# Attention: the loops over the middle head pairs written out on three engines

## What was changed

Five loops, run by the engines, become Python loops, which write the body out once for each pair, with constants in place of register values. GpSimd's loop stays.

```diff
@@ ScalarE
-            with act.Fori(0, ALL_PAIRS - 1) as p:
+            for p in range(ALL_PAIRS - 1):
@@ VectorE
             pair(0, False, 0, FIRST)
-            with dve.Fori(1, PAIRS - 1) as p:
+            for p in range(1, PAIRS - 1):
                 pair(p, False, 0, MIDDLE)
             pair(PAIRS - 1, False, 0, BRIDGE)
             pair(PAIRS, True, 0, MIDDLE)
-            with dve.Fori(PAIRS + 1, ALL_PAIRS - 1) as p:
+            for p in range(PAIRS + 1, ALL_PAIRS - 1):
                 pair(p, True, 1, MIDDLE)
             pair(ALL_PAIRS - 1, True, 1, LAST)
@@ TensorE
             pair(0, False, FIRST)
-            with pe.Fori(1, PAIRS - 1) as p:
+            for p in range(1, PAIRS - 1):
                 pair(p, False, MIDDLE)
             pair(PAIRS - 1, False, BRIDGE)
-            with pe.Fori(PAIRS, ALL_PAIRS - 1) as p:
+            for p in range(PAIRS, ALL_PAIRS - 1):
                 pair(p, True, MIDDLE)
             pair(ALL_PAIRS - 1, True, LAST)
```

## The computation

```python
q, k, v = (_split_heads(x @ W + b, 16) for W, b in ((Wq, bq), (Wk, bk), (Wv, bv)))
pattern = jnp.einsum('bhid,bhjd->bhij', k, q) / 8        # 2048 x 2048 for each head
prob = jax.nn.softmax(pattern, axis=-2)
out = jnp.einsum('bhis,bhid->bhsd', prob, v)
x = x + ga * (concat_heads(out) @ Wo + bo)
# then: layer norm, two layers of window attention and MLP, one more residual
```

## Baseline

| | before |
|---|---|
| median of 3 runs | 4878.4 us |
| profiled execution, its own time | 4882.99 us |
| its span | 4881.1 us |
| mean granted TensorE clock | 0.971 |
| TensorE matmuls busy | 4565.5 us (94%), x21552 |
| VectorE busy | 3426.1 us (70%) |
| ScalarE busy | 2212.1 us (45%) |
| GpSimd busy | 2728.9 us (56%) |
| instructions in the trace | 65202 |
| instruction queues q8 and q14 | 191 packets, 3.13 MB and 171 packets, 1.40 MB |

### Its profile

The page is one execution under the profiler, slowest core; times in us unless marked ns, Lnnn a source line. Parts: engine busy times, 40 slices in busy tenths (PEclk is TensorE's granted clock), DMA queues, the critical chain, the costliest instruction groups (busy, mean ns, idle before and its releaser), DMA issues.

```text
span 4881.1 us, 65202 instructions
## 1 busy us (share of the span) xinstructions
PE 4565.5 (94%) x21552; PEld 2792.1 (57%) x21552; DVE 3426.1 (70%) x4564; ACT 2212.1 (45%) x3535; POOL 2728.9 (56%) x1172
## 2 busy tenths in 40 slices
PE   7999999999999999999999999858999897999898
PEld 5555555555555555555555555426766675777576
DVE  7887878778788788787787787565555454666354
ACT  5444444444444444444444444325665343656442
POOL 3655656566556665675666565606666223666322
PEclk9999999999999999999999999979999998999898
DMA  2000000000000000000000000010000100000001
GB/s 65 1 5 5 2 6 1 6 6 1 6 5 2 5 1 6 6 1 6 5 2 6 5 2 2 1 56 1 1 1 1 36 1 18 1 1 1 1 0 35
DMA packets 56826, 37.55 MB, mean 8 GB/s; under 512 B 32572, under 2 KB 55056, under 8 KB 56464
## 3 DMA queue, kind: packets, MB, share of 16 engines
q1 hardware_dynamic: 56464, 33.02, 2.3%
HBM read 28.54 MB, written 4.19 MB: 7 GB/s over the span
## 4 chain that ended last, share of the span: by engine, by line
POOL 48%; issue 26%; PE 13%; DVE 7%; ACT 4%; POOLq 1%; DMA 0%; DVEq 0%; SPq 0%; ACTq 0%
POOL accp L708 36%; PE psum L1705 4%; POOL lp L730 4%; PE psum L1580 3%; POOL accp L704 3%; POOL rnorm L720 2%; POOL qk_u L725 2%; DVE ssq L1180 1%; ACT lp L894 1%; PE psum L1626 1%; ACT qk_sq L878 1%; PE psum L1718 1%; DVE qk_w L1192 1%; DVE lneg L1206 1%; PE psum L411 1%
## 5 line engine op out<-in xcount | busy, mean ns | idle before, releaser
L708 POOL TENSOR_TENSOR accp<-accp,prob 128x1024 f32<-128x1024 f32 x640 | 1618.9, 2530 | 684.3 <-ACT prob L848 651.9
L848 ACT ACTIVATE prob<-psum 128x1024 f32<-128x1024 f32 x1024 | 1042.7, 1026 | 1547.4 <-PE psum L1431 1395.8
L1076 DVE TENSOR_REDUCE mx<-psum 128x1 f32<-128x512 f32 x1984 | 1276.0, 684 | 420.3 <-PE psum L1402 354.7
L1442 PE MATMUL psum<-prob,vv 128*64 128x512 f32 x4096 | 996.0, 607 | 0.0
L1430 PE MATMUL psum<-qhh,klh 128*128 128x512 f32 x2048 | 829.4, 405 | 39.8 <-issue 20.7
L1431 PE MATMUL psum<-qlm,kh 65*128 65x512 f32 x2048 | 818.0, 399 | 0.0
L1402 PE MATMUL psum<-klh,qhh 128*128 128x512 f32 x1984 | 711.3, 419 | 14.2 <-DVE mx L1076 10.0
L1402 PEld LDWEIGHTS psum<-klh,qhh 128*128 128x128 f32 x1984 | 347.9, 190 | 413.9 <-DVE mx L1076 245.4
L1442 PEld LDWEIGHTS psum<-prob,vv 128*64 128x64 f32 x4096 | 249.5, 136 | 513.1 <-issue 370.2
L1430 PEld LDWEIGHTS psum<-qhh,klh 128*128 128x128 f32 x2048 | 392.2, 191 | 199.8 <-issue 87.2
L1431 PEld LDWEIGHTS psum<-qlm,kh 65*128 65x128 f32 x2048 | 391.7, 191 | 91.7 <-issue 7.0
(11 more groups left out here) (190 smaller groups left out, 6534.1 us busy)
## 6 DMA issues: line engine op xcount, KB each, us to landing
rot_l<-const_rot SPq DMA_DIRECT2D x2, 2048.0 KB, 8.5
out<-lpT SPq DMA_DIRECT2D x32, 128.0 KB, 1.8
wqkv_l<-L_ffn_wqkv SPq DMA_DIRECT2D x4, 768.0 KB, 9.7
w_l<-L_ffn_w SPq DMA_DIRECT2D x4, 682.0 KB
wqk<-L_attn_Wq SPq DMA_DIRECT2D x32, 64.0 KB, 2.1
wqk<-L_attn_Wk SPq DMA_DIRECT2D x32, 64.0 KB, 2.0
wv_p<-L_attn_Wv SPq DMA_DIRECT2D x16, 128.0 KB, 2.2
wo_p<-L_attn_Wo SPq DMA_DIRECT2D x16, 128.0 KB, 2.0
```

Of the source, the lines that this page charges most:

```text
L708: pool.tensor_tensor(acc_p[cp][:], first[:], prob[kt % PRING][:], ALU.add).then_inc(pool_sum, 1)
L848: act.activation(prob[t % PRING][:], psum[:, S_BANK + 2 * (t % 2):S_BANK + 2 * (t % 2) + 2, :].rearrange("p a b -> p (a b)"), ACT.Exp, sca ...
L1076: dve.tensor_reduce(mx4[:, j // CHUNKS, j % CHUNKS:j % CHUNKS + 1], ps, AX_X, ALU.max).then_inc(ring_free, 1)
L1442: mm = pe.matmul(psum[j * DH:(j + 1) * DH, O_BANK, :], vv[:, kt, s * DH:(s + 1) * DH], prob[t % PRING][:, j * T:(j + 1) * T], start=(kt == ...
```

## Forecast, written ahead of the run

TensorE was taken to bound the attention, losing time only at loop jumps: 20.7 us of gaps plus 20 us of clock dips, minus some 3 us, leaves 38 us. Forecast 4840 us, 8 times in 10 between 4818 and 4866.

## Timing with the edit

Run time stayed within half a per cent, down by 0.43%.

The kernel after takes 4859.49 us (median of 5 runs, 4854.72 to 4860.93), the kernel before 4884.57 us over the same series (4864.67 to 4885.84). The ratio is 0.9957, with a 95% interval of 0.9937 to 0.9977: faster by 0.4%, where some 0.8% was forecast.

A forecast was written before the change was run, and what follows sets the result against it.

The forecast's parts named there:

- TensorE sets the pace in the attention: In the attention stage TensorE is the bottleneck, busy 98.96 us of 100 in both straight-line and looped pairs.
- Time is lost where a loop body jumps back: At TensorE's 11 jumps back, gaps of 20.7 us in 16 places plus clock dips of about 20 us would go.
- the 20 us forecast: Granted clock falling after pairs of gaps at the jumps: some six dips, 3.4 us for the one worked out, about 20 us.
- the 38 us of the sum: Expected saving at the loop boundaries: 20.7 us of gaps plus 20 us of dips, minus some 3 us of data waits.
- The prediction's cross-check: Pair starts on ScalarE: 192.8 us a looped pair against 189.6 us entered without a jump; 11 x 3.2 = 35 us.
- Constants in place of register values give nothing inside a body: Inside loop bodies, register arithmetic and register waits cost the path nothing, so writing them as constants gains nothing.
- The way to the other side: Longer code makes TensorE, VectorE and ScalarE wait for instructions, 95 us in place of 41, 4932 us; over 0.5% slower: 0.06.
- GpSimd is idle at the boundaries: GpSimd keeps its loop, but has nothing to do where the pairs' loop bodies end, so its jumps were given no cost.

## Review

### Why the prediction was right about the loops and wrong about the time

**The main cause.** Writing the loops out is worth 45.2 us over the head pairs 1 to 14 of the 16 once a race between VectorE and GpSimd is kept out of both kernels (2699.87 to 2654.65 us). The race: both engines start an add of exponentials at nearly the same time, and the one that comes second waits for the other. As the change was made, those pairs got only 24.7 us shorter (2710.93 to 2686.26 us), because VectorE now loses that race in all of them: two of its adds in each pair take 3.27 us instead of 1.22 us, and TensorE, which sets the pace, waits twice 0.94 us for the row maxima that VectorE takes behind them (once in pair 7). A middle pair takes 191.3 us with the race lost and 188.9 us with it won. A delay of a quarter of a microsecond on GpSimd ahead of its rival adds, with nothing else changed, took the kernel after from 4859.49 to 4814.73 us and those waits from 29 to none. The lost races thus cost 31.6 us in these pairs. The kernel before had lost the race too, but only in 3 of the 14 pairs; the same delay took 11.1 us out of its pairs, of which the race explains some 8 us; the rest is within what clock dips differ by between two profiles of a looped kernel (20.5 and 13.7 us lost in these pairs). That leaves 45.2 - (31.6 - 11.1) = 24.7 us.

**TensorE sets the pace in the attention: right.** It is busy 99.21 us of 100 in the steady stretches after.

**Time is lost where a loop body jumps back: right.** The 20.7 us of gaps on TensorE with nothing to wait for vanished from the trace. The granted clock's dips at the jumps went too. Before, the clock stood at half of full speed in six stretches of these pairs, 41 us in all, which lost 20.5 us: five behind a jump (17.1 us, against the 20 us forecast) and one behind a wait of 3.3 us in pair 7. After, only the one in pair 7 is left, 1.7 us lost. Over the whole execution the mean rose from 0.971 to 0.974, which is 0.029 x 4881.1 - 0.026 x 4857.7 = 15.3 us less time lost. Four of the five dips stood in the first loop, where two gaps followed each jump, as the prediction had it; that loop was slower also because all three lost races of the kernel before lay in it (pairs 1, 4 and 6). TensorE and VectorE written out together, with the race held off, gave 33.7 us against the 38 us of the sum. It needed both: with TensorE alone written out the kernel took 4876.26 us, 0.1% off and not resolved, as TensorE then ran into VectorE's own stop of 3.17 us at its jump. The prediction's cross-check, 35 us from the starts of the pairs on ScalarE, came near partly by luck: its mean of 192.8 us a pair also held those three lost races and the pair between the batches, which takes 199.5 us with no jump in it.

**Constants in place of register values give nothing inside a body: wrong, and this is the step that failed.** The sum had no term for a change inside the bodies. It was argued from equal busy times of TensorE in a looped and a straight stretch, 98.96 us of 100. But in the kernel before ScalarE loops over pair 0 too, so both stretches had its register work in them, and the comparison couldn't show it. With TensorE and VectorE written out and ScalarE in its loop the looped stretch still has 98.98 us, with ScalarE alone written out it has 99.23 us. Freed of its register values, ScalarE starts each exponential 0.04 us behind its matmul instead of 0.19 us. That had two effects of opposite sign. It shortened the 14 pairs by 11.5 us with the race held off (2666.13 to 2654.65 us). That is 0.8 us a pair, in five places of 0.12 to 0.17 us, the largest at the third score tile of each head, which waits for the head's first exponential. And it moved GpSimd's adds 0.15 us forward, from a tie with VectorE's to a certain lead. ScalarE alone written out made the kernel slower, 4890.16 us, ratio 1.0017 [1.0007, 1.0027]. The lost races cost 31.6 us after against 11.1 us before as the delay measures them, 20.5 us more. So in place of the 38 us forecast the 14 pairs gave 33.7 + 11.5 - 20.5 = 24.7 us.

The races are not ScalarE's doing alone. With only TensorE and VectorE written out, so that the adds still lay 0.02 us apart, VectorE lost the race in 23 of 28 cases, and the same delay took 29.2 us out of the 14 pairs (2695.30 to 2666.13 us). ScalarE's earlier start makes the loss certain; what TensorE's and VectorE's written-out code changes in the tie stays open.

**The way to the other side: not what happened.** Stalls of instruction supply in the longer code were feared. The kernel after has none on TensorE in these pairs, and its instruction queues moved less, 2.57 and 0.67 MB against 3.13 and 1.40 MB.

**"GpSimd is idle at the boundaries" was true and beside the point.** The collision isn't at a boundary but inside the pair: VectorE reaches an add, after two output tiles, just as GpSimd starts its second one in a row. The profile of the kernel before had the sign of it: VectorE's adds of one shape took 2078 ns in the mean, with a minimum of 1214 and a maximum of 3442 ns, and the adds of 3.27 us in pair 15, where ScalarE has no loop, showed what constants there would do. Neither was read.

**What stays open.** With ScalarE back in its loop and the other two written out, the kernel took 4864.2 us, as long as the kernel after, though the adds were back at a tie: it fell against VectorE in 23 of 28 cases in that trace, against 6 of 28 before. What decides a tie wasn't found. Some 10 us that the kernel after gained behind the attention with the delay go with the granted clock there, which lost 106.3 us in place of 120.2 us behind pair 14; what raised it wasn't found.

### What to carry to other kernels

When work on one engine is made to start sooner, look for pairs of instructions on VectorE and GpSimd that start at nearly the same time: here one shape had durations that differed by a factor of three in one trace, its price depended on who came first, and a change of 0.15 us elsewhere settled it for all iterations. Try a delay of the one off the critical path: 0.23 us on GpSimd brought 31.6 us here. To test whether register work in a loop costs anything, compare stretches in which every engine concerned is in a loop in one and straight in the other; and write out all the engines that jump at the same boundary: TensorE alone gave 0.1%, not resolved, as it ran into VectorE's jump.

### What the runs showed of the hardware that was not expected

- Two adds of 128x1024 float32, on VectorE and GpSimd at once, go one after the other: VectorE 1.22 us and GpSimd 3.49 us in one order, 3.27 and 2.37 us in the other. For VectorE that is 2.05 us for an order that differs by 0.15 us of arrival.
- At recorded starts of 1666.48 us for GpSimd and 1666.50 us for VectorE, VectorE won, though its record is the later one; at 297.56 and 297.58 us it lost. The recorded start doesn't tell who was first when it is that close. The Trainium skill, page "Perfetto Trace Analysis", section "Summary: the profiler window per engine type", has VectorE's reported window begin when the ALU starts and leaves the read ahead of it outside; these starts fit that, but no run here shows the read itself.
- ScalarE in a loop, with waits against register values, began an exponential 0.19 us after the modelled end of its matmul, and 0.04 us with constants.
- A jump back held VectorE for 3.17 us and TensorE for 1.30 us with nothing to wait for. In the loop over pairs 1 to 6 TensorE stopped a second time some 3 us later, for 0.8 to 1.3 us, and its clock fell to half behind four of these five jumps; behind the six single stops of 1.1 to 1.6 us of the other loop it fell once.
